# GNN layer 0 with its count rows in SBUF, 58 instead of 48 x projections ahead, and an order of half tiles with its own statistics schedule

## What was changed

- The reciprocal counts, split in three bf16 parts, no longer go to DRAM and back as a row per half tile. They are written once (9 small DMAs) to SBUF as rows of 3 x 42 partitions; `spread_r` picks a half tile's three rows by a one-hot column of a constant `pick`, broadcast as the 126x128 weights of the same 512 column matmul.
- 58 half tiles of x are projected in the edge stage, 40 are left for layer 0; an `order` list mixes them evenly (about 3 of 5 have been projected ahead). The projections behind the last edge block alternate between two PSUM banks, and the last edge work of PE is mixed among them.
- The loops of layer 0 are written out on all engines; the statistics of the two kinds of half tiles have their own lags.
- The edge loads 2 and 3 stand ahead of later pieces of the zeros and of the first x loads; the ten small vector loads come later. The positions of a block are computed at the tiles 0 and 1 of the next block instead of 1, 3 and 5.

```diff
-    XH = 2 * EBF
+    MORE = 10
+    XH = NBF + MORE
+    NX = NH - XH
+    order, xs, pj = [], 0, 0
+    for j in range(NH):
+        if (2 * xs * (NH - 1) + NX - 1) // (2 * (NX - 1)) == j:
+            order.append((2 * xs if xs < NBF - MORE else NHF + xs - (NBF - MORE), xs, None))
+            xs += 1
+        else:
+            k = pj * MORE // XH
+            more = (pj + 1) * MORE // XH > k
+            order.append((2 * (NBF - MORE + k) if more else 2 * (pj - k) + 1, None, pj))
+            pj += 1
+    xat = [j for j, o in enumerate(order) if o[1] is not None]
...
-        r_rows = nc.dram_tensor("r_rows", (3, NT * P), bf16, kind="Internal").ap()
+        def r_rows(t):
+            return (rr01[:, t // RS, :] if t // RS < 2 else rr2[:])[0:3 * RS, :]
...
+        def px_bank(i):
+            return 5 if isinstance(i, int) and i > 2 * (EBF - XLAG) and i % 2 else 6
...
             load_edges(1, 1)
-            pieces(0, PIECE[1])
+            pieces(0, PIECE[0])
             load_edges(2, 2)
-            load_px(0, 0)
+            pieces(PIECE[0], PIECE[1])
             pieces(PIECE[1], PIECE[2])
-            load_px(1, 1)
             load_edges(3, 3)
-            for k, v in enumerate((None, b0, b1, b2, g0, bt0, g1, bt1, g2, bt2)):
-                sp.dma_start(vraw[k:k + 1, :], ...).then_inc(v_in, 16)
-            load_px(2, 2)
-            load_px(3, 3)
+            for i in range(PER):
+                load_px(i, i)
...
-            for k in range(3):
-                sp.dma_start(r_rows[k, :].rearrange("(a p l) -> p a l", a=HT, p=RG),
-                             rsplit[:, k, :].rearrange("p (a l) -> p a l", a=HT)).then_inc(r_out, 16)
+            for t in range(0, RG, RS):
+                n = min(RS, RG - t)
+                for k in range(3):
+                    sp.dma_start(r_rows(t)[k * RS:k * RS + n, :], rsplit[t:t + n, k, :]).then_inc(r_in, 16)
...
+            def positions(b, r_, k):
+                if first_block(b - 1):
+                    slots(0, 0, k, HT, BI, 4)
+                elif not first_block(b):
+                    slots(b - 1, (r_ - 1) % RING, k)
...
-                    if first_block(b - 1) and i in (1, 3, 5):
-                        slots(0, 0, i // 2, HT, BI, 4)
-                    elif not first_block(b) and i in (1, 3, 5 if tiles_of(b) > 5 else 3):
-                        slots(b - 1, (r_ - 1) % RING, i // 2)
+                    if i in (0, 1):
+                        positions(b, r_, 2 * i)
                     select(t, i, r_)
+                    if i == 0:
+                        positions(b, r_, 1)
...
+            for j in range(NH + 5):
+                if j + 1 < NH:
+                    onehots(j + 1)
+                if 3 <= j < NH + 3 and order[j - 3][1] is not None:
+                    left.append(j - 3)
+                if j >= 5 and order[j - 5][1] is None:
+                    left.append(j - 5)
+                room = NH if j >= NH else 2 if order[j][1] is not None else len(left) > 1
+                while left and room:
+                    stat0(left.pop(0))
+                    room -= 1
+                if j == PART + 12:
+                    gather_first(0)
...
-                nc.tensor.matmul(ps[:, 1 + s % 2, :], ones3[:], rrow[0:3, s % 2, :], start=True, stop=True).then_inc(rb_done, 1)
+                nc.tensor.matmul(ps[:, 1 + j % 2, :], pick[:, t % RS:t % RS + 1].to_broadcast([3 * RS, P]), r_rows(t),
+                                 start=True, stop=True).then_inc(rb_done, 1)
...
+            for j in range(NH):
+                if j + 2 < NH:
+                    spread_r(j + 2)
+                if j + 3 in xat:
+                    xT(xat.index(j + 3))
+                mz(j)
```

More of the change, by code:

```diff
@@ L72, in gnn_resnorm_kernel @@
     PIECE = [LEVEL[b] // 4 - 2 for b in range(EB)]
-    XH = 2 * EBF
+    MORE = 10
[12 more added lines that the diff above has]
+    xat = [j for j, o in enumerate(order) if o[1] is not None]
     assert N % BI == 0 and NHF % BANKS == 0 and 0 < PL < P and 0 < EPL < P and HT * P == 512
-    assert NE - EBF * BI == HT and EBF % RING == 0 and XH == NBF and NBF % BANKS == 0 and FAR > E * NT + SLOTS
+    assert NE - EBF * BI == HT and EBF % RING == 0 and 2 * EBF == NBF and sorted(o[0] for o in order) == list(range(NH)) and NBF % BANKS == 0 and FAR > E * NT + SLOTS
     assert all((b - a) * NT % (ZP * ZT) == 0 for a, b in zip(ZB, ZB[1:]))
@@ L247, in hcol, with half_of, px_half, z_free @@
             return h[:, bass.ds(q * HC, HC)] if not isinstance(q, int) else h[:, q * HC:(q + 1) * HC]
[L251 to L274, removed]
+        def half_of(t):
+            return t if t >= NHF else t // 2 + t % 2 * NBF
+        def px_half(i):
+            return i + NBF if not isinstance(i, int) or i < NBF else i - MORE
+        def px_bank(i):
+            return 5 if isinstance(i, int) and i > 2 * (EBF - XLAG) and i % 2 else 6
+        def z_free(eng, j):
+            if j >= PER:
+                n, p = order[j - PER][1:]
+                eng.wait_ge(z_out if n is None else hx_ready, (p if n is None else n) + 1)
         def zcol(q):
@@ L426, in _ @@
                 feed(b, b % RING)
+                if b == EBF // 2:
+                    load_vectors()
             for i in range(2 * (EBF - XLAG) + 4, XH):
                 load_px(i, i % PER)
[L430 to L447, removed]
+            def load_x(n):
+                if n < NX:
+                    wait(sp, xT_done, n - 1)
+                    t, s = order[xat[n]][0], n % 2
+                    if t >= NHF:
+                        sp.dma_start(xr[0:PL, s, :], x_last[:, t - NHF, :]).then_inc(x_in[s], 16)
+                    else:
+                        sp.dma_start(xr[:, s, :], x_full[:, 0, t // 2, :]).then_inc(x_in[s], 16)
@@ L449, in _, with load_table @@
+            def load_table(j):
+                if j < NH:
+                    wait(sp, mz_done, j - 3)
+                    n, t = HT * RW, order[j][0]
+                    sp.dma_start(tabr[:, j % PER, :], tab[:, t * n:(t + 1) * n]).then_inc(tab_in[j % PER], 16)
             sp.wait_ge(px_T, XH)
-            load_x(0, 0, 0)
-            load_x(1, 1, 0)
+            load_x(0)
+            load_x(1)
             sp.wait_ge(rsplit_ok, 1)
-            for k in range(3):
-                sp.dma_start(r_rows[k, :].rearrange("(a p l) -> p a l", a=HT, p=RG),
-                             rsplit[:, k, :].rearrange("p (a l) -> p a l", a=HT)).then_inc(r_out, 16)
+            sp.wait_ge(rr2_ok, 1)
@@ L465, in _ @@
             sp.wait_ge(px_Mc, XH)
[L466 to L490, removed]
+            load_table(0)
+            for j in range(1, PER):
+                load_table(j)
+            for n in range(len([j for j in xat if j < 3])):
+                load_x(n + 2)
+            for j in range(NH):
+                load_table(j + PER)
+                if j + 3 in xat:
+                    load_x(xat.index(j + 3) + 2)
             sp.wait_ge(mz_done, NHF + 1)
@@ L589, in _, with add0 @@
             rebuild(pool, gather_scatter)
-            def add0(t, s):
-                pool.wait_ge(z_out, split_index(t, s) + 1)
+            def add0(t, p):
+                pool.wait_ge(z_out, p + 1)
                 pool.sem_inc(turn, 1)
-                v = hcol(half_of(t, s))
+                v = hcol(half_of(t))
                 nc.gpsimd.tensor_tensor(v, v, zbuf, ALU.add).then_inc(add_done, 1)
             pool.wait_ge(px_Mc, XH)
-            halves(pool, lambda t, s: None if has_x(t, s) else add0(t, s))
+            for t, n, p in order:
+                if n is None:
+                    add0(t, p)
             def moments(k, r, last):
@@ L680, in x_P @@
                 act.wait_ge(px_M, i + 1)
-                nc.scalar.activation(hcol(i + NBF), ps[:, 6, :], ACT.Copy).then_inc(px_Mc, 1)
+                nc.scalar.activation(hcol(px_half(i)), ps[:, px_bank(i), :], ACT.Copy).then_inc(px_Mc, 1)
             def block_copies(b, r_):
@@ L719, in _, with copy_xT, relu_x, take_z @@
             rebuild(act, copies)
-            def copy_xT(n, s, free):
+            def copy_xT(n):
                 act.wait_ge(xT_done, n + 1)
[L723 to L742, removed]
+                wait(act, mx_done, n - 1)
+                w = HT * np_(order[xat[n]][0])
+                nc.scalar.activation(stage[:, n % 2, 0:w], ps[:, XBANK[n % 2], 0:w], ACT.Copy).then_inc(xT_ready, 1)
+            def relu_x(j):
+                act.wait_ge(mz_done, j + 1)
+                t = order[j][0]
+                nc.scalar.activation(hcol(half_of(t)), ps[:, 4 + j % PER, 0:HT * np_(t)], ACT.Relu, bias=bias[:, 0:1]).then_inc(hx_ready, 1)
+            def take_z(j, p):
+                act.wait_ge(mz_done, j + 1)
+                wait(act, add_done, p)
+                nc.scalar.activation(zbuf, ps[:, 4 + j % PER, :], ACT.Copy).then_inc(z_out, 1)
+            def relu_p(t, p):
+                act.wait_ge(add_done, p + 1)
+                v = hcol(half_of(t))
```

(114 more changed lines are left out.)

74 lines of the change are left out of this document (23 added, 51 removed).

## The program it belongs to

```python
# x (50000, 128), edge_attr (25000, 128), src (25000,), all weights 128 wide
sums = segment_sum(edge_attr, src, 50000)
cnt  = segment_sum(ones(25000), src, 50000)
v_e  = sums / maximum(cnt, 1.0)[:, None]
out  = concatenate([x, v_e, u[zeros]], axis=1)          # 50000 x 384
for W, b, g, bt in ((W0, b0, g0, bt0), (W1, b1, g1, bt1), (W2, b2, g2, bt2)):
    out = relu(out @ W.T + b)
    out = batchnorm(out, g, bt)                          # mean and variance over all 50000 rows
return layernorm(x + out)
```

## The kernel as it stood

| | before |
|---|---|
| median of 3 runs | 870.99 us (869.47 to 875.76) |
| profiled execution, its own time | 872.11 us |
| span of its profile | 870.2 us |
| busy PE / DVE / ACT / POOL | 775.0 / 683.4 / 517.3 / 331.2 us |
| POOL scatter L567, x196 | 189.2 us busy, mean 965 ns |
| DVE one-hot L970, x392 | 109.8 us busy, mean 343 ns; four of one half tile take 1.12 us in the timeline |
| DVE statistics L978, x288 | 197.0 us busy, mean 690 ns |
| PE busy, 100 to 150 / 275 to 300 / 350 to 375 us | 50.00 / 5.99 / 25.00 us |
| last scatter issued; first load of layer 0; batch norm of layer 0 done | 286.91; 290.10; 510 us |

### Profiler output for the unedited kernel

The page is one execution under the profiler, slowest core; times in us unless marked ns, Lnnn a source line. Parts: engine busy times, 40 slices in busy tenths (PEclk is TensorE's granted clock), DMA queues, the critical chain, the costliest instruction groups (busy, mean ns, idle before and its releaser), DMA issues.

```text
span 870.2 us, 18870 instructions
## 1 busy us (share of the span) xinstructions
PE 775.0 (89%) x3988; PEld 518.0 (60%) x3988; DVE 683.4 (79%) x2327; ACT 517.3 (59%) x965; POOL 331.2 (38%) x669
## 2 busy tenths in 40 slices
PE   5698999998993499999999889998999899999990
PEld 3477888886872276677676544443444466666660
DVE  6586888886862288888888668886888699999993
ACT  2143545544551055555555457875788689999992
POOL 1377767776777232332232200000000045544541
PEclk9898999999996599999999899998999999999996
DMA  9998978884333366666666420000000179999972
GB/s 293 287 331 296 296 245 249 266 269 151 110 112 90 105 190 190 202 194 193 199 195 178 142 85 0 0 0 1 0 0 0 34 239 329 326 323 320 324 285 106
DMA packets 72699, 155.67 MB, mean 179 GB/s; under 512 B 11856, under 2 KB 12840, under 8 KB 72670
## 3 DMA queue, kind: packets, MB, share of 16 engines
q1 hardware_dynamic: 66398, 142.45, 52.0%
q0 software_dynamic: 6272, 12.91, 4.5%
HBM read 90.62 MB, written 64.69 MB: 178 GB/s over the span
## 4 chain that ended last, share of the span: by engine, by line
PE 41%; DVE 13%; DMA 5%; issue 3%; ACT 1%; POOL 1%; DVEq 1%; SPq 1%; POOLq 0%; ACTq 0%
PE ps L1289 20%; PE ps L1243 8%; DVE oneh L1054 6%; PE ps L1239 5%; DMA xr<-r_rows 3%; PE ps L1231 3%; DVE h L1068 3%; PE ps L1224 3%; DMA h<-in_x 1%; DVE h L1041 1%; PE ps L1312 1%; PE ps L1304 1%; DVE stats L978 1%; POOL edge_table L567 0%; DVE oneh L1060 0%
## 5 line engine op out<-in xcount | busy, mean ns | idle before, releaser
L567 POOL DMA_INDIRECT edge_table<-rows,posI x196 | 189.2, 965 | 96.1 <-issue 75.4
L978 DVE BATCH_NORM_STATS2 stats<-h (+1 forms) x288 | 197.0, 690 | 32.2 <-ACT h L778 31.1
L1289 PE MATMUL ps<-h,oneh 128*128 (+1 forms) x384 | 170.3, 606 | 5.8 <-DVE oneh L1022 5.8
L970 DVE SCALAR_TENSOR_TENSOR oneh<-lo_row,tabr,ps 128x128 f32<-128x128 f32 (+1 forms) x392 | 109.8, 343 | 63.3 <-PE ps L1243 41.1
L778 ACT ACTIVATE h<-ps,bias 128x512 f32 (+1 forms) x192 | 131.9, 687 | 41.7 <-PE ps L1289 34.9
L861 DVE CUSTOM_DVE_ANT_0 junk<-ohh,ps 128x392 bf16<-128x392 bf16 x196 | 109.7, 560 | 48.2 <-PE ps L1156 46.6
L1289 PEld LDWEIGHTS ps<-h,oneh 128*128 128x128 f32 x384 | 74.3, 195 | 98.2 <-issue 94.2
L596 POOL TENSOR_TENSOR h<-h,xr 128x512 f32 (+1 forms) x48 | 60.8, 1267 | 157.0 <-ACT xr L736 141.2
L1243 PEld LDWEIGHTS ps<-oneh,tabr 128*128 128x128 f32 x784 | 101.9, 196 | 25.0 <-issue 24.0
L1243 PE MATMUL ps<-oneh,tabr 128*128 128x128 f32 (+1 forms) x784 | 106.0, 279 | 0.0
L1312 PEld LDWEIGHTS ps<-ident,stage 128*128 128x128 f32 (+1 forms) x592 | 76.7, 193 | 44.4 <-ACT stage L789 25.4
(11 more groups left out here) (149 smaller groups left out, 1173.7 us busy)
## 6 DMA issues: line engine op xcount, KB each, us to landing
xr<-in_x SPq DMA_DIRECT2D x100, 256.0 KB, 4.3
tabr<-edge_table SPq DMA_DIRECT2D x98, 258.0 KB, 2.9
h<-in_x SPq DMA_DIRECT2D x90, 256.0 KB, 4.2
out<-h SPq DMA_DIRECT2D x90, 256.0 KB, 4.4
edge_table<-zero SPq DMA_DIRECT2D x28, 790.1 KB, 11.3
er<-in_edge_attr SPq DMA_DIRECT2D x24, 512.0 KB, 6.5
edge_table<-zero SPq DMA_DIRECT2D x2, 1580.2 KB, 12.0
edge_table<-rows,posI POOLq DMA_INDIRECT x196
```

The lines of the kernel that those rows point to most:

```text
L567: pool.indirect_dma_start(out=table[:, :], out_offset=bass.IndirectOffsetOnAxis(ap=posI[0:tp(t), t:t + 1], axis=0), in_=rows[0:tp(t), b % ...
L970: last = nc.vector.scalar_tensor_tensor(out=oneh[:, s % 2, c], in0=lo1_row[:, 0:pn], scalar=tabr[:, s, j * RW + D:(j + 1) * RW], in1=ps[:, ...
L978: nc.vector.bn_stats(dst, hcol(q)).then_inc(stl[l], 1)
L1289: nc.tensor.matmul(ps[:, s, 0:HT * pn], WS, hcol(q), start=True, stop=True).then_inc(mm[l], 1)
```

## Expected

PE was taken as the limit of layer 0, with DVE close behind; in the edge stage POOL scattered nearly without pause and PE was as full. 871 - 18 (layer 0) - 8 (edge stage) = 845 us, range 833 to 858 us.

## Measured

Run time went down by 2.8%.

The changed kernel takes 846.7 us (median of 4 runs, 840.71 to 851.47) against 871.44 us before: a ratio of 0.9724, interval 0.9677 to 0.977. The profiled execution took 847.93 us, its span is 845.8 us. The sum is the forecast one, 845 us, but its parts are not.

A forecast was written before the change was run, and what follows sets the result against it.

The forecast's parts named there:

- ten projections leave layer 0: Layer 0, PE: ten pairs of projection and x transposition move out, 10 x 1.45 = 14.5 us of PE saved.
- the count rows' way through DRAM: Layer 0: its end saves 4 us of PE's waits for late rows; PE starts about 2 us sooner.
- DVE takes back perhaps 2 us: Layer 0: DVE needs 1.81 us per half tile, close behind PE's 1.90, so perhaps 2 us of gain is lost.
- 8 of POOL's 12.2 us in the edge stage: Edge stage near 30 us: earlier edges and positions save 8 us of POOL's 12.2 us stop; PE is as full there.
- the moved projections fit behind the last edge block: End of edge stage: ten projections at 1.6 to 1.9 us each just fit PE's 17 idle us while POOL scatters.
- 18 us forecast for layer 0: Layer 0 in all, from projections, count rows and earlier start, less what DVE takes back: about -18 us.

## Review

### Why the prediction was right in sum and wrong in its parts

**The main cause: a wider spreading matmul, for which the prediction had no term, and count rows that are on chip when it asks for them.** Of the 24.4 us between the two profiled runs, 22.5 us lie in layer 0 (from its first table load to the first matmul of layer 1: 220.5 us before, 198.0 us after). Spreading the count rows used to be a matmul over 3 rows among matmuls over 128. The change made it one over 126 rows, only because three rows had to be picked out of a resident block. With 48 half tiles projected ahead and rows through DRAM, widening it, with all else equal, took layer 0 from 217.1 to 202.2 us and the time from 866.8 to 849.4 us; keeping the rows on chip then took layer 0 to 192.2 us. With nothing but that width changed in the kernel before, layer 0 fell from 220.5 to 209.5 us and the time by 1.8% (ratio 0.9822, 0.9757 to 0.9887). Counted from the first table load to the end of the kernel, the width gives 12.1 us in the first pair of kernels and 8.9 us in the second.

The two parts need each other. With 58 projected ahead, as in the changed kernel, the width alone gave 0.8 us of layer 0 (215.9 to 215.1 us) while the rows came through DRAM, since PE's waits for rows took it back, and the rows on chip gave 17.1 us on top of it. So in the changed kernel 17.9 us are shown for both together; a 3 row matmul over rows on chip, which would part them there, was not run. The written-out loops with their new order of statistics are worth some 3.4 us.

In the trace each table product was followed after 0.99 us by the 3 row matmul, and that after 0.32 us by the next operation; with 126 rows the distances are 0.89 and 0.22 us. The granted clock was 1.00 with either width from 325 to 450 us, so the clock is not the reason. The page "TensorEngine Tiling (Array Packing)" of the Trainium skill, section "Key Properties", says that changing the tiling mode drains the engine. Whether a 3 row matmul among 128 row ones is such a change, and whether a drain is what passes in those 0.1 us, no run here shows; they show the time, not its inside.

**Step: ten projections leave layer 0, worth 14.5 us.** This fell. The changed kernel with only 48 projected ahead took 842.85 us (ratio 0.9677, 0.9602 to 0.9751) against 846.7 us with 58 (0.9724, 0.9677 to 0.977), and its layer 0 took 192.2 us instead of 198.0 us. The times' intervals overlap, so what is shown is that ten more bring nothing; that they cost some us rests on one trace of each, where three traces with the same layer 0 lie between 197.3 and 199.5 us. The step took the distances between PE's instructions for their cost. They held the gaps of the narrow matmul, and once these were gone PE needed 3.53 us for a pair of half tiles instead of 4.06 us. DVE needs as much: 2 x (1.12 + 0.69) = 3.62 us by its durations, which overlap a little. So there was nothing left to relieve. As an estimate from the new distances, a half tile that was projected ahead takes PE 1.11 us and one with x 2.42 us, in all 174 us with 48 ahead and 161 us with 58, while DVE needs 98 x 1.81 = 177 us with either. Nor did the ten bring their 14.5 us where the narrow matmul and the rows through DRAM were left as before: layer 0 took 215.9 us with 58 ahead and 217.1 us with 48, while PE's waits for rows from 300 to 450 us were 11.2 us instead of 0.4 us. What the uneven order adds is read in waits between 300 and 450 us: PE for DVE's one-hot matrices 19.7 us instead of 3.3 us, DVE for PE 16.1 instead of 10.9 us, ACT for POOL's addition 15.0 us. That this order of two light half tiles and a heavy one causes them is argued from these waits; another order of the 58 was not tried.

**Step: the count rows' way through DRAM, worth 4 us of waits and 2 us at the start.** The start was right: from the first table load to the first product with the table 7.95 us became 6.17 us. The 4 us of waits were too small. With 48 ahead and a 126 row matmul, keeping the rows on chip took layer 0 from 202.2 to 192.2 us; in the changed kernel, putting them through DRAM again cost 17.1 us of layer 0 and 14.4 us of time (861.13 against 846.7 us). The step counted only the waits that the trace of before showed. There the slow PE covered most of them: with the wide matmul in the kernel before, waits for rows between 300 and 450 us rose from 1.2 to 11.3 us. A wait that a slower engine covers is not seen until that engine is faster.

**Step: DVE takes back perhaps 2 us.** Right in kind: DVE and PE now pace each other. Between 300 and 450 us of the trace of before DVE waited 28.2 us for PE's table products, and PE never for DVE; now each waits for the other. The size of this step was not measured by itself.

**Step: 8 of POOL's 12.2 us in the edge stage.** The stop was explained by positions (where a block's edges go in the table) that waited for the edges of a later block; the trace bears this out, and the stop went. But the last scatter was issued only 1.9 us earlier (285.01 against 286.91 us), and with the order of the loads and the times of the positions put back the time was 849.29 us, 2.6 us more and within the intervals. Even the 1.9 us are no firm gain: three traces with the edge stage of the changed kernel have that scatter at 281.92, 282.29 and 285.01 us, two with that of the kernel before at 282.83 and 286.91 us. The 12.2 us came back as stops of 4.0, 3.8 and 7.1 us. What they waited for was tested by asking for the zeros later, with the same bytes in all: the time fell to 838.76 us (ratio 0.9583, 0.9511 to 0.9656, clear of the changed kernel's 0.9677 to 0.977), edge loads landed in 10.2 instead of 14.3 us, and the stops shrank to one of 1.8 us before 100 us. So zeros queued ahead of edges and of x were the limit there. That an order of loads then only chooses who waits fits the run with the old order, and was tested by no other order. The prediction named PE as what would take 4 of the 12.2 us; it looked at the share of busy time and not at the DMA engines, busy 0.91 and 0.95 of the first and second 50 us.

**Step: the moved projections fit behind the last edge block.** Right: the last was done at 278.5 us, and the last scatter was issued at 285 us.

The total came out right by luck, since the errors had opposite signs: 18 us forecast for layer 0 against 22.5, 8 for the edge stage against 2. Within layer 0 it was luck too: 14.5 us forecast for the ten projections did not come, and the width of the matmul, which had no term, with the waits for rows stood in for them.

### What to carry to other kernels

Distances between instructions on a full engine are a cost of the sequence, not of each operation: before moving work off it, look for a gap that repeats at one instruction, as the 0.23 us of idle weight load behind the 3 row matmuls did here. A gap of this kind is a hint and no proof, as the weight load also stood idle 0.24 us at the table products, with 3 rows and with 126. Where a narrow matmul stands among wide ones, try it padded with zero rows, and look at once for the waits that a faster engine brings to light. And before a stop is counted as gain, see whether the DMA queue is full in the same stretch; if so the stop moves unless bytes leave or are asked for later.

### What the runs showed of the hardware

A bf16 matmul with 512 columns over 126 rows cost less than one over 3 rows among 128 row matmuls: in the profile both last 0.38 to 0.39 us, but the instruction behind it began after 0.22 instead of 0.32 us, and it began itself 0.89 instead of 0.99 us behind the group ahead of it. The weight load's rows of the kernel before show it as idle time that nothing in the profile ends:

```profile
403.01 0.09 PEld L1231 LDWEIGHTS ps<-xr,ones 3*128 3x128 bf16 x1
403.33 0.42 PEld L1224 LDWEIGHTS ps<-ident,xr 128*128 128x128 f32 x4 [0.23 <-issue]
```

With 126 rows, 48 half tiles ahead and the rows through DRAM, the same two weight loads follow each other at once:

```profile
352.17 0.10 PEld L1265 LDWEIGHTS ps<-xr,ones 126*128 126x128 bf16 x1
352.28 0.58 PEld L1258 LDWEIGHTS ps<-ident,xr 128*128 128x128 f32 x4
```

The page "TensorE: Matmul & The Clock Gate" of the Trainium skill, section "Why this matters for your kernels", says that a single matmul over 32 rows takes the same time as one over 128. The durations here agree (0.38 us for 3 rows, 0.38 us for 126). The distances to the neighbours, which the sum has to be made of, differ by 0.1 us on either side.
